# Layer 0 of a graph kernel: gathers in one row through two units of three banks, transposes and codes in one bank

## The chip, the cores and the metric

One Trainium2 chip, one core. The metric is the device time of one execution in microseconds; the median of the runs counts. Five engines work side by side and meet through semaphores: TensorE (PE in the profile, its weight loads PEld), VectorE (DVE), ScalarE (ACT), GpSimd (POOL) and SyncE (SP, which here only issues DMAs). TensorE writes its results to PSUM, eight banks of 512 float32 values in each of 128 partitions; VectorE and ScalarE read them there.

## What is computed

Two layers over a graph of 8192 nodes with 128 features and an adjacency matrix of int32. Layer 0 takes for each node the maximum over its neighbours' features, adds it to the node's own and normalizes. Layer 1 is a graph attention over the result.

```python
def _L0_gnn_ref(X, adj):
    mask = adj != 0
    def body(_, mrows):
        vals = jnp.max(jnp.where(mrows[:, :, None], X[None, :, :], neg), axis=1)
        has_nbr = jnp.any(mrows, axis=1)
        return (None, jnp.where(has_nbr[:, None], vals, 0.0))
    ...
x = _layernorm(x + _L0_gnn_ref(x, adj))
x = _layernorm(x + _L1_gnn_ref(x, L1_gnn_W, L1_gnn_a, adj, 8192))
```

An entry of the matrix is set with a chance of 1/256 and the matrix is made symmetric, so a row has some 64 neighbours among its 8192 columns, and a block of 127 columns mostly holds one or none of them, sometimes several.

## The kernel before

Layer 0 goes over 16 chunks of 512 rows (destination nodes). In a chunk the 8192 columns are cut into 13 groups of 5 blocks of 127 columns (65 blocks, the last group shifted back to end at the last column). Per chunk, group and block:

- SP loads a tile of 128 rows and 635 columns of the matrix (four tiles `t` for a group). ScalarE converts it to bf16 (`convert`: `adj_b`) and makes layer 1's penalty out of it in the same function (`pen_o`, stored by SP).
- TensorE transposes a block (`transposes`, four of 128 x 128 into a half of bank 7, `ps_t`); ScalarE squares it into SBUF (`take_transposed`, signal `t_out`); one matmul with a triangular matrix (`ranks`, bank 6, `ps_c`) gives each neighbour its number within the block; ScalarE takes this code twice, as it is (`code`) and, by a Relu, as the selector of each row's first neighbour (`first`), both from PSUM (`take_code`). This runs two groups ahead of the gathers.
- VectorE turns codes into selectors for the second to fifth neighbour (`select`, one operation for a whole group and one pick). 
- TensorE gathers: with the selector as the moving operand, three matmuls (the features are held as three bf16 parts) put the picked neighbour's features into a bank (`gather`). A step is one pick `k` of 0 to 4 of one group: five gathers into five banks, one for each block of the group. There are 65 steps in a chunk and 1040 in all.
- VectorE keeps the maximum: banks 0 and 1 as pair 0 (`keep_pair`), banks 2 and 3 as pair 1, bank 4 alone (`keep_solo`), each into its own part of `best`. TensorE may fill a pair again when the maximum of the step before was taken (`pair_kept`).

Blocks with more than five neighbours in some row need extra picks. How many rounds each block needs is counted on the fly: the counts in a code's first row go by DMA into one partition each (`move_counts`), ScalarE sums the excess (`sum_excess`), makes a field of four bits of each (`make_fields`), SP moves the five fields to one partition (`move_fields`), and ScalarE packs them into one word (`pack_fields`). TensorE and VectorE load the word at a group's beginning (`read_picks`) and branch on its fields. The first extra of step `k` is gathered at the step's end into bank 5 (`gather_first`, `ps_x`, selector `sel_x`), rounds beyond it in the next step (`gather_more`, selector `sel_y`). VectorE takes the extra's maximum in the next step, behind pair 0 and into pair 0's first bank, and waits before and after it (`keep_extra`).

The order of a step is written out by hand. TensorE: transposes for two groups ahead, pair 0, pair 1, further rounds, rank, single bank, first extra. VectorE: pair 0, extras, a selection (none in step 3), pair 1, single bank. ScalarE: transposed copy, then `convert` with its penalty (in steps 0 to 3), code and first, in step 1 excess sum and fields, in step 3 the pack. At the end of a chunk VectorE merges the five parts of `best` into the result. The loop over chunks is a hardware loop on every engine; the 13 groups are unrolled in it.

Of the kernel before, what the change touches and what calls it, by code (L numbers as in the profile page):

```python
# [5 lines left out]
P = 128  # L6
# [23 lines left out]
FLOOR = -1.0e38  # L30
NO_LOGIT = -1.0e20
# [4 lines left out]
def resnorm_graph_kernel(nc, x, adj, W, a, out):  # L36
# [16 lines left out]
    RANKS = PICKS - 1  # L53

# [4 lines left out]
    with ctx:  # L59
# [29 lines left out]
        best = sb0("best", [P, BLOCKS, CHUNK], F32)  # L89
# [13 lines left out]
        low_g = sb0("low_g", [P, GROUPS, F], F32)  # L103
# [44 lines left out]
        ps_g, ps_x, ps_c = ps[:, 0:BLOCKS, :], ps[:, 5, :], ps[:, 6, :]  # L148
        ps_t = ps[:, 7, :].bitcast(BF16)
# [35 lines left out]
        pair_done = [sem("pair_done0"), sem("pair_done1")]  # L185
        pair_kept = [sem("pair_kept0"), sem("pair_kept1")]
        solo_done = sem("solo_done")
        solo_kept = sem("solo_kept")
# [81 lines left out]
        def _(sp):  # L270
            for s, credit in ((groups_done, 1), (picks_ready, 1), (pair_kept[0], 1), (pair_kept[1], 1),
                              (solo_kept, 1), (maxima_kept, 1), (x_maxed, 1)):
                sp.sem_inc(s, credit)
# [138 lines left out]
        def _(act):  # L412
# [7 lines left out]
            def convert(m, g, t):  # L420
# [4 lines left out]
                               ACT.Sign).then_inc(converted, 1)  # L425
                if not isinstance(m, int) or m > 0:
# [4 lines left out]
            def take_transposed(u, j):  # L431
                act.wait_ge(t_done, u + 1)
                if not isinstance(u, int) or u > 1:
                    act.wait_ge(rank_done, u if j == 0 else u - 1)
                act.activation(adj_t[:, j % 2, :], ps_t[:, (j % 2) * CHUNK:(j % 2 + 1) * CHUNK], ACT.Square  # L435
                               ).then_inc(t_out, 1)

            def take_code(u, g, q):
                act.wait_ge(rank_done, u + 1)
                act.activation(code[:, three_apart[g], q, :], ps_c[:, :], ACT.Copy).then_inc(code_ready, 1)  # L440
                act.activation(first[:, three_apart[g], q, :], ps_c[:, :], ACT.Relu, bias=edge[:, 0:1]  # L441
                               ).then_inc(first_ready, 1)
# [33 lines left out]
            for g in range(2):  # L476
                for t in range(TILES):
                    convert(g, g, t)
                for q in range(BLOCKS):
                    take_transposed(g * BLOCKS + q, g * BLOCKS + q)  # L480
                    high_part(split)
                    take_code(g * BLOCKS + q, g, q)
                    if split > 0:
                        middle_part(split - 1)
                    split += 1
            for t in range(TILES):
                convert(2, 2, t)
            for g in range(split, GROUPS):
# [150 lines left out]
        def _(pe):  # L639
            pe.wait_ge(const_ready, 1)  # L640

            def transposes(u, m, g, q):
# [3 lines left out]
                if not isinstance(u, int) or u > 1:  # L646
                    pe.wait_ge(t_out, u if j == 0 else u - 1)
                h = (j % 2) * CHUNK
                for t in range(TILES):
                    last = pe.transpose(ps_t[:, h + t * P:h + (t + 1) * P], adj_b[:, two_apart[g], t, q, :], ident[:, :])  # L650
                last.then_inc(t_done, 1)

            def ranks(u, g, q):
                j = g * BLOCKS + q
                pe.wait_ge(t_out, u + 1)
                if not isinstance(u, int) or u > 0:
                    pe.wait_ge(code_ready, u)
                    pe.wait_ge(first_ready, u)
                pe.matmul(ps_c[:, :], rank_w[:, :], adj_t[:, j % 2, :], start=True, stop=True  # L659
                          ).then_inc(rank_done, 1)  # L660
# [47 lines left out]
            pe.wait_ge(gone_ready, 3)  # L708
            with pe.Fori(0, CHUNKS) as c:
                for g in range(GROUPS):  # L710
                    m = c * GROUPS + g
                    ga = (g + 2) % GROUPS
                    pe.wait_ge(picks_ready, m + 2)
                    word = read_picks(pe, three_apart[g])
                    for k in range(PICKS):
# [108 lines left out]
        def _(dve):  # L824
# [65 lines left out]
            def keep_pair(b, j, c, p):  # L890
                dve.wait_ge(pair_done[p], b + 1)
                acc, got = best[:, 2 * p:2 * p + 2, :], ps_g[:, 2 * p:2 * p + 2, :]
                if j == 0:
                    dve.wait_ge(maxima_kept, c + 1)
                    dve.tensor_copy(acc, got).then_inc(pair_kept[p], 1)
                else:
                    dve.wait_ge(pair_kept[p], b + 1)
                    dve.tensor_tensor(acc, acc, got, ALU.max).then_inc(pair_kept[p], 1)  # L898

            def keep_solo(b, j, c):  # L900
                dve.wait_ge(solo_done, b + 1)
                if j == 0:
                    dve.tensor_copy(best[:, 4, :], ps_g[:, 4, :]).then_inc(solo_kept, 1)
                else:
                    dve.wait_ge(solo_kept, b + 1)
                    dve.tensor_tensor(best[:, 4, :], best[:, 4, :], ps_g[:, 4, :], ALU.max).then_inc(solo_kept, 1)  # L906
# [5 lines left out]
            def keep_extra(nth, b):  # L912
# [6 lines left out]
            def keep_extras(more, slot, q, b):  # L919
                with dve.If(more > 0):  # L920
                    rounds = rounds_of(dve, more)
                    base = dve.snap(slots, min_val=1, max_val=MAX_SLOTS)
                    with dve.If(rounds > 1):
                        with dve.Fori(1, rounds) as e:
# [5 lines left out]
                            keep_extra(base + e - 1, b)  # L930
                    keep_extra(base + rounds - 1, b)
                    dve.reg_add(slots, slots, rounds)

            select(0, 0, 1)
            with dve.Fori(0, CHUNKS) as c:
                for g in range(GROUPS):
# [3 lines left out]
                    for k in range(PICKS):  # L940
                        j = g * BLOCKS + k
                        b = c * CU + j
# [4 lines left out]
                        keep_pair(b, j, c, 0)  # L947
                        if j > 0:
                            keep_extras(*late, b)
# [6 lines left out]
                        keep_pair(b, j, c, 1)  # L956
                        keep_solo(b, j, c)
                        late = (more, three_apart[g], k)
                        if j == CU - 1:
                            keep_extras(*late, b)  # L960
# [5 lines left out]
                for p in range(2):  # L966
                    dve.wait_ge(pair_kept[p], (c + 1) * CU + 1)
                dve.tensor_tensor(best[:, 0:2, :], best[:, 0:2, :], best[:, 2:4, :], ALU.max).then_inc(maxima_step, 1)
                dve.wait_ge(maxima_step, 2 * c + 1)
                dve.tensor_tensor(best[:, 0, :], best[:, 0, :], best[:, 1, :], ALU.max).then_inc(maxima_step, 1)  # L970
                dve.wait_ge(maxima_step, 2 * c + 2)
# [286 lines left out]
```

## Time and profile before

| | us |
|---|---|
| median of 3 runs | 6734.8 (6734.39 to 6735.8) |
| the profiled execution | 6733.9 |
| its span | 6732.2 |
| TensorE busy | 5782.1 (86%) |
| VectorE busy | 6092.4 (90%) |
| ScalarE busy | 4911.3 (73%) |

All durations below are of the one profiled execution. A row of a timeline has the start and the length in us, the engine, the line, the operation with its output and inputs, and in brackets how long the engine had been idle and what ended that. Equal instructions in a row are merged (x12). A matmul's length holds its whole way through the array; the next one starts long before its end, so distances between starts tell more. Lines by group give the busy time, the mean length in ns, and the idle time just before, with the engine and line that ended it. Layer 0's loop over chunks begins at about 95 us and ends at about 4500.

### The profile page before, as it was taken

How to read it: one execution, taken by the hardware profiler on the slowest of the kernel's cores; microseconds unless marked ns; L12 is line 12 of the kernel's file. 1: busy time of each engine (PE TensorE's matmuls, PEld its weight loads, DVE VectorE, ACT ScalarE, POOL GpSimd, SP SyncE). 2: the span in 40 equal slices, each digit the busy share in tenths (PEclk: the TensorE clock that was granted, in tenths of full speed). 3: DMA queues.
4: the chain of work that ended last, by engine and by line, in shares of the span. 5: the costliest groups of instructions: out<-in, count | busy, mean ns of one | idle time of the engine just before them, and what ended most of it. 6: DMA issues, size and time to landing. Idle time of an engine off the chain costs nothing.

```text
span 6732.2 us, 124150 instructions
## 1 busy us (share of the span) xinstructions
PE 5782.1 (86%) x34108; PEld 3508.1 (52%) x34583; DVE 6092.4 (90%) x7121; ACT 4911.3 (73%) x7980; POOL 5.8 (0%) x34
## 2 busy tenths in 40 slices
PE   4999989999999999999999999985577777777777
PEld 2444434444444444444444444443577777777776
DVE  7999989999999999999999999983999999999997
ACT  6777767767777776777777767662788888888886
POOL 0000000000000000000000000000000000000000
PEclk9999999999999999999999999997788888888888
DMA  4333333333333333333333333321222222222212
GB/s 104 103 95 94 98 82 98 93 91 92 95 92 95 95 93 92 104 95 93 99 95 98 93 92 98 91 78 52 69 69 69 69 68 69 66 71 64 73 62 66
DMA packets 311456, 574.54 MB, mean 85 GB/s; under 512 B 35346, under 2 KB 169190, under 8 KB 310518
## 3 DMA queue, kind: packets, MB, share of 16 engines
q1 hardware_dynamic: 301988, 561.01, 29.5%
q8 instruction: 325, 5.32, 0.3%
q10 hardware_dynamic: 8658, 4.23, 0.3%
q14 instruction: 485, 3.97, 0.2%
HBM read 422.60 MB, written 141.43 MB: 84 GB/s over the span
## 4 chain that ended last, share of the span: by engine, by line
PE 64%; DVE 16%; issue 12%; ACT 5%; DVEq 2%; ACTq 0%; DMA 0%; SPq 0%; another core or an unknown queue 0%
PE ps L667 42%; PE ps L809 10%; DVE best L898 6%; PE ps L801 6%; PE ps L650 3%; PE ps L659 3%; DVE best L915 3%; DVE wts L1123 2%; ACT wts L559 2%; ACT wT L579 2%; ACT pen L565 1%; DVEq L258 0%; DVE sel_all L887 0%; DVEq L964 0%; DVE best L906 0%
## 5 line engine op out<-in xcount | busy, mean ns | idle before, releaser
L667 PE MATMUL ps<-sel_all,parts 128*128 128x512 bf16 x15136 | 3687.0, 382 | 152.9 <-DVE best L898 100.1
L898 DVE TENSOR_TENSOR best<-best,ps 128x1024 f32<-128x1024 f32 x2048 | 2481.2, 1217 | 147.7 <-PE ps L667 123.4
L667 PEld LDWEIGHTS ps<-sel_all,parts 128*128 128x128 bf16 x15600 | 1461.9, 98 | 1806.7 <-DVE best L898 258.4
L440 ACT ACTIVATE code<-ps 128x512 bf16<-128x512 f32 x1050 | 624.1, 594 | 1097.5 <-PE ps L659 999.8
L809 PE MATMUL ps<-hid,wT 128*128 128x128 f32 x8192 | 1086.7, 292 | 43.6 <-ACT wT L579 43.6
L809 PEld LDWEIGHTS ps<-hid,wT 128*128 128x128 f32 x8192 | 1048.7, 208 | 55.4 <-ACT wT L579 55.4
L801 PE MATMUL ps<-identf,wts 128*128 128x128 f32 x4096 | 580.8, 292 | 432.8 <-DVE wts L1123 432.8
L887 DVE TENSOR_SCALAR sel_all<-code,cap_k 128x2560 bf16<-128x2560 bf16 x833 | 734.7, 882 | 59.6 <-DVE best L915 42.9
L801 PEld LDWEIGHTS ps<-identf,wts 128*128 128x128 f32 x4096 | 506.0, 152 | 447.9 <-DVE wts L1123 388.4
L441 ACT ACTIVATE sel_all<-ps,edge 128x512 bf16<-128x512 f32 x1050 | 714.2, 680 | 0.0
L579 ACT ACTIVATE wT<-ps 128x1024 f32<-128x1024 f32 x512 | 518.1, 1028 | 255.7 <-PE ps L809 251.4
L435 ACT ACTIVATE adj_t<-ps 128x512 bf16<-128x512 bf16 x1050 | 614.9, 586 | 115.7 <-PE ps L650 114.9
L906 DVE TENSOR_TENSOR best<-best,ps 128x512 f32<-128x512 f32 x1024 | 697.7, 681 | 0.0
L428 ACT ACTIVATE pen_o<-adj_i,big 128x635 bf16<-128x635 int32 x844 | 693.4, 822 | 0.0
L423 ACT ACTIVATE adj_b<-adj_i 128x635 bf16<-128x635 int32 x844 | 615.6, 729 | 0.0
L565 ACT ACTIVATE pen<-wts,half 128x2048 bf16<-128x2048 f32 x256 | 514.2, 2009 | 126.2 <-DVE dmax L1074 126.2
L1123 DVE SCALAR_TENSOR_TENSOR wts<-wts,col 128x2048 f32<-128x2048 f32 x256 | 600.7, 2346 | 2.3
L1074 DVE CUSTOM_DVE_ANT_0 wts<-wts,pen 128x2048 f32<-128x2048 f32 x256 | 586.1, 2290 | 10.8 <-DVE wts L1059 1.5
L650 PEld LDWEIGHTS ps<-ident,adj_b 128*128 128x128 bf16 x4200 | 322.8, 99 | 363.9 <-issue 99.1
L572 ACT ACTIVATE wts<-wts,col 128x2048 f32<-128x2048 f32 x256 | 511.8, 1999 | 0.0
L650 PE MATMUL ps<-ident,adj_b 128*128 128x128 bf16 x4200 | 410.8, 221 | 105.7 <-issue 70.9
L1059 DVE SCALAR_TENSOR_TENSOR wts<-dcol,s_all,dlow 128x2048 f32<-128x2048 f32 x192 | 450.2, 2345 | 0.2 <-DVE dlow L1048 0.2
(136 smaller groups left out, 2799.3 us busy)
## 6 DMA issues: line engine op xcount, KB each, us to landing
adj_i<-in_adj SPq DMA_DIRECT2D x848, 317.5 KB, 3.3
pen_scratch<-pen_o SPq DMA_DIRECT2D x844, 158.8 KB, 3.3
pen<-pen_scratch SPq DMA_DIRECT2D x256, 512.0 KB, 4.3
m_x<-in_x SPq DMA_DIRECT2D x16, 256.0 KB, 2.7
dcol<-d_scratch SPq DMA_DIRECT2D x1, 4096.0 KB, 12.3
out_x<-x_all SPq DMA_DIRECT2D x4, 1024.0 KB, 7.5
x_all<-in_x ACTq DMA_DIRECT2D x13, 280.0 KB, 5.2
counts<-code SPq DMA_DIRECT2D x209, 5.0 KB
```

Of the source, the lines that this page charges most:

```text
L428: act.activation(pen_o[:, t, :], adj_i[:, t, :], ACT.Relu, bias=big[:, 0:1], scale=-BIG).then_inc(pen_made, 1)
L440: act.activation(code[:, three_apart[g], q, :], ps_c[:, :], ACT.Copy).then_inc(code_ready, 1)
L441: act.activation(first[:, three_apart[g], q, :], ps_c[:, :], ACT.Relu, bias=edge[:, 0:1]).then_inc(first_ready, 1)
L579: act.activation(wT[:, j % 2, :], ps[:, 2 * ring[j]:2 * ring[j] + 2, :].rearrange("p a b -> p (a b)"), ACT.Copy).then_inc(turned_out, 1)
L650: last = pe.transpose(ps_t[:, h + t * P:h + (t + 1) * P], adj_b[:, two_apart[g], t, q, :], ident[:, :])
L667: last = pe.matmul(dst, parts[:, part, blk, :], picked, start=(part == 0), stop=(part == 2))
L801: last = pe.transpose(ps[:, 2 * ring[j] + i // 4, (i % 4) * P:(i % 4 + 1) * P], wts[:, par, b * P:(b + 1) * P], identf[:, :])
L809: last = pe.matmul(po[par], wT[:, j % 2, i * P:(i + 1) * P], hid[:, b, :], start=(b == 0), stop=(b == NT - 1))
L887: dve.tensor_scalar(sel[:, k - 1, :, :], code[:, three_apart[g], :, :], cap_k[:, k:k + 1], 128.0 - k, ALU.min, ALU.is_equal).then_inc(sel_ ...
L898: dve.tensor_tensor(acc, acc, got, ALU.max).then_inc(pair_kept[p], 1)
L906: dve.tensor_tensor(best[:, 4, :], best[:, 4, :], ps_g[:, 4, :], ALU.max).then_inc(solo_kept, 1)
L1123: dve.scalar_tensor_tensor(w, w, col[:, par, 4:5], w, ALU.is_ge, ALU.mult).then_inc(thr_done, 1)
```

## The change

- The five gathers of a step, step after step, form one row of 325 banks in a chunk. It is cut into units of three banks (107 of them), then one of two and two of one (`unit_sizes`). Even units use banks 0 to 2, odd ones banks 3 to 5. TensorE waits at a unit's first bank until VectorE has taken the unit before the last (`unit_kept`), and signals at its last bank (`unit_done`). VectorE takes a unit in one operation (`keep_unit`) into one of two accumulators of three banks. In a step it takes the first unit that ends there, then the extras, the selection, and the other units that end there (`ends_in`).
- Extras use bank 6 and have an accumulator of their own, `best_x`, which is set to the least float at each chunk's end. The waits on the pair and behind the maximum are gone.
- Transposes and codes share bank 7: a transpose waits for the previous code (`code_ready`). `rank` comes behind the third gather of a step, further rounds behind the fourth.
- ScalarE makes the penalty apart from the conversion, one step later and between code and first (`penalize`); first is made from the code in SBUF (`take_first`); the pack comes in step 2.
- SP issues the fields' transfer behind the first tile's load and penalty store, not the second's.
- TensorE reads the picks' word for the next group in a group's last step and holds it in a register.
- The merge at a chunk's end has five operations and a fill in place of three operations.

```diff
-        ps_g, ps_x, ps_c = ps[:, 0:BLOCKS, :], ps[:, 5, :], ps[:, 6, :]
-        ps_t = ps[:, 7, :].bitcast(BF16)
+        ps_g, ps_x = [ps[:, 0:TRIPLE, :], ps[:, TRIPLE:2 * TRIPLE, :]], ps[:, 6, :]
+        ps_c, ps_t = ps[:, 7, :], ps[:, 7, :].bitcast(BF16)[:, 0:CHUNK]
...
-                        if t == 1:
+                        if t == 0:
                             move_fields(m + 1)
...
+            def take_first(u, g, q):
+                act.wait_ge(code_ready, u + 1)
+                act.activation(first[:, three_apart[g], q, :], code[:, three_apart[g], q, :], ACT.Relu,
+                               bias=edge[:, 0:1]).then_inc(first_ready, 1)
...
                         take_code(b + 2 * BLOCKS, ga, k)
+                        if k > 0:
+                            penalize(m + 3, gb, k - 1)
+                        take_first(b + 2 * BLOCKS, ga, k)
                         if k == 1:
                             sum_excess(m + 1)
                             make_fields(m + 1)
-                        if k == 3:
+                        if k == 2:
                             pack_fields(m + 1, three_apart[(g + 1) % GROUPS])
...
-                if not isinstance(u, int) or u > 1:
-                    pe.wait_ge(t_out, u if j == 0 else u - 1)
+                if not isinstance(u, int) or u > 0:
+                    pe.wait_ge(code_ready, u)
...
-                        for p in range(2):
-                            pe.wait_ge(pair_kept[p], b + 1)
-                            for q in (2 * p, 2 * p + 1):
-                                last = gather(ps_g[:, q, :], g * BLOCKS + q, picked[:, q, :])
-                            last.then_inc(pair_done[p], 1)
-                        if j > 0:
-                            gather_more(*late)
-                        ranks(b + 2 * BLOCKS, ga, k)
-                        pe.wait_ge(solo_kept, b + 1)
-                        gather(ps_g[:, 4, :], g * BLOCKS + 4, picked[:, 4, :]).then_inc(solo_done, 1)
+                        for q in range(BLOCKS):
+                            i, e = place_of[j * BLOCKS + q]
+                            if e == 0:
+                                pe.wait_ge(unit_kept[i % 2], c * (UNITS // 2) + i // 2 + 1)
+                            last = gather(ps_g[i % 2][:, e, :], g * BLOCKS + q, picked[:, q, :])
+                            if e == unit_sizes[i] - 1:
+                                last.then_inc(unit_done[i % 2], 1)
+                            if q == 1 and k == PICKS - 1:
+                                pe.wait_ge(picks_ready, m + 3)
+                                pe.reg_mov(held, read_picks(pe, three_apart[(g + 1) % GROUPS]))
+                            if q == 2:
+                                ranks(b + 2 * BLOCKS, ga, k)
+                            if q == 3 and j > 0:
+                                gather_more(*late)
...
+            def keep_unit(i, c):
+                par, size, nth = i % 2, unit_sizes[i], i // 2
+                acc, got = best[:, par, 0:size, :], ps_g[par][:, 0:size, :]
+                dve.wait_ge(unit_done[par], c * (UNITS // 2) + nth + 1)
...
+                    dve.wait_ge(unit_kept[par], c * (UNITS // 2) + nth + 1)
+                    dve.tensor_tensor(acc, acc, got, ALU.max).then_inc(unit_kept[par], 1)
...
                 dve.wait_ge(x_gathered, nth)
-                dve.wait_ge(pair_kept[0], b + 2)
-                dve.tensor_tensor(best[:, 0, :], best[:, 0, :], ps_x[:, :], ALU.max).then_inc(x_maxed, 1)
-                dve.wait_ge(x_maxed, nth + 1)
+                dve.wait_ge(x_maxed, nth)
                 carry(dve)
+                dve.tensor_tensor(best_x[:, :], best_x[:, :], ps_x[:, :], ALU.max).then_inc(x_maxed, 1)
...
-                        keep_pair(b, j, c, 0)
+                        keep_unit(ends_in[j][0], c)
...
-                        keep_pair(b, j, c, 1)
-                        keep_solo(b, j, c)
+                        for i in ends_in[j][1:]:
+                            keep_unit(i, c)
```

## Rows read from the trace of the kernel before

**Rows 1.** Windows of the whole core: busy us (x count) per engine, clock, DMA, GB/s.

```profile
95.00:4500.00 4405.00, 4108.68 (x21286) 1922.66 (x21757) 4037.38 (x4636) 3160.43 (x6031) 0.00 (x0) 0.99 0.35 94
```

**Rows 2.** Timelines of TensorE, then VectorE, in one plain step.

```profile
2081.68 0.39 PE L650 MATMUL ps<-ident,adj_b 128*128 128x128 bf16 x4
...
2084.49 0.38 PE L659 MATMUL ps<-adj_t,rank_w 128*128 128x512 bf16 x1
...
2085.36 0.39 PE L650 MATMUL ps<-ident,adj_b 128*128 128x128 bf16 x4
...
2083.40 1.22 DVE L898 TENSOR_TENSOR best<-best,ps 128x1024 f32<-128x1024 f32 x1 [0.49 <-PE ps L667]
2084.54 0.88 DVE L887 TENSOR_SCALAR sel_all<-code,cap_k 128x2560 bf16<-128x2560 bf16 x1
2085.34 1.21 DVE L898 TENSOR_TENSOR best<-best,ps 128x1024 f32<-128x1024 f32 x1
2086.47 0.68 DVE L906 TENSOR_TENSOR best<-best,ps 128x512 f32<-128x512 f32 x1
2087.06 0.35 DVE L909 TENSOR_SCALAR sel_x<-code,cap_k 128x512 bf16<-128x512 bf16 x1
```

**Rows 3.** The same timelines where an extra pick falls: VectorE, then TensorE.

```profile
2054.43 1.22 DVE L898 TENSOR_TENSOR best<-best,ps 128x1024 f32<-128x1024 f32 x1
2055.68 0.69 DVE L915 TENSOR_TENSOR best<-best,ps 128x512 f32<-128x512 f32 x1
2056.61 0.89 DVE L887 TENSOR_SCALAR sel_all<-code,cap_k 128x2560 bf16<-128x2560 bf16 x1 [0.24 <-DVE best L915]
2057.41 1.21 DVE L898 TENSOR_TENSOR best<-best,ps 128x1024 f32<-128x1024 f32 x1
...
2058.68 1.47 PE L667 MATMUL ps<-sel_all,parts 128*128 128x512 bf16 x6 [0.61 <-DVE best L898]
```

**Rows 4.** Who waited for whom, on TensorE: us in total, times, longest.

```profile
PE ps L667 <- DVE best L898: 100.1, 144, 1.1
PE ps L667 <- DVE best L915: 76.3, 67, 1.5
...
PE ps L667 <- DVE best L895: 28.4, 27, 2.9
```

**Rows 5.** Groups of instructions by line, kept apart by shape.

```profile
L898 DVE TENSOR_TENSOR best<-best,ps 128x1024 f32<-128x1024 f32 x2048 | 2481.2, 1217 | 147.7 <-PE ps L667 123.4 <-DVE best L915 14.3
...
L915 DVE TENSOR_TENSOR best<-best,ps 128x512 f32<-128x512 f32 x321 | 220.0, 685 | 60.5 <-PE ps L667 52.5 <-remote 1.0
```

**Rows 6.** Timeline of all engines around an excess sum: rank and ScalarE.

```profile
2005.74 0.38 PE L659 MATMUL ps<-adj_t,rank_w 128*128 128x512 bf16 x1
...
2006.15 0.60 ACT L440 ACTIVATE code<-ps 128x512 bf16<-128x512 f32 x1 [0.62 <-PE ps L659]
...
2008.43 0.57 ACT L435 ACTIVATE adj_t<-ps 128x512 bf16<-128x512 bf16 x1
...
2009.42 0.38 PE L659 MATMUL ps<-adj_t,rank_w 128*128 128x512 bf16 x1
...
2009.53 0.81 ACT L428 ACTIVATE pen_o<-adj_i,big 128x635 bf16<-128x635 int32 x1
...
2010.24 0.57 ACT L440 ACTIVATE code<-ps 128x512 bf16<-128x512 f32 x1
```

**Rows 7.** Timeline of all engines at a chunk's end.

```profile
2036.79 0.81 PE L667 MATMUL ps<-sel_all,parts 128*128 128x512 bf16 x3
...
2038.54 0.68 DVE L906 TENSOR_TENSOR best<-best,ps 128x512 f32<-128x512 f32 x1
...
2041.24 0.69 DVE L973 TENSOR_TENSOR x_all<-best 128x512 f32 x1 [0.16 <-DVE best L970]
...
2046.68 1.22 DVE L895 COPY best<-ps 128x1024 f32<-128x1024 f32 x1 [4.74 <-issue]
...
2049.89 1.47 PE L667 MATMUL ps<-sel_all,parts 128*128 128x512 bf16 x6 [0.46 <-DVE best L895]
```

More of the change, by code:

```diff
@@ L30 @@
 FLOOR = -1.0e38
+LEAST = -3.4028234663852886e38
 NO_LOGIT = -1.0e20
@@ L53, in resnorm_graph_kernel @@
     RANKS = PICKS - 1
+    TRIPLE = 3
+    unit_sizes = [TRIPLE] * ((NBLK * PICKS - 4) // TRIPLE) + [2, 1, 1]
+    UNITS = len(unit_sizes)
+    assert sum(unit_sizes) == NBLK * PICKS and UNITS % 2 == 0
+    place_of = [(i, e) for i in range(UNITS) for e in range(unit_sizes[i])]
+    ends_in = [[i for n, (i, e) in enumerate(place_of) if n // BLOCKS == j and e == unit_sizes[i] - 1]
+               for j in range(NBLK)]
     d_dram = nc.dram_tensor("d_scratch", (1, N), F32, kind="Internal").ap()
@@ L88, in resnorm_graph_kernel @@
         sel_y = sb0("sel_y", [P, CHUNK], BF16)
-        best = sb0("best", [P, BLOCKS, CHUNK], F32)
+        best = sb0("best", [P, 2, TRIPLE, CHUNK], F32)
+        best_x = sb0("best_x", [P, CHUNK], F32)
         pen_o = sb0("pen_o", [P, TILES, GCOLS], BF16)
@@ L102, in resnorm_graph_kernel @@
         picks = sb0("picks", [1, 4, 1], I32)
-        low_g = sb0("low_g", [P, GROUPS, F], F32)
+        low_g = best.rearrange("p s e n -> p (s e n)")[:, 0:GROUPS * F].rearrange("p (g f) -> p g f", f=F)
         low_p = sb0("low_p", [P, F], F32)
@@ L270, in _ @@
         def _(sp):
-            for s, credit in ((groups_done, 1), (picks_ready, 1), (pair_kept[0], 1), (pair_kept[1], 1),
-                              (solo_kept, 1), (maxima_kept, 1), (x_maxed, 1)):
+            for s, credit in ((groups_done, 1), (picks_ready, 1), (unit_kept[0], 1), (unit_kept[1], 1),
+                              (maxima_kept, 1), (x_maxed, 1)):
                 sp.sem_inc(s, credit)
@@ L655, in ranks @@
                 pe.wait_ge(t_out, u + 1)
[L656 to L660, printed above, removed]
+                pe.matmul(ps_c, rank_w[:, :], adj_t[:, j % 2, :], start=True, stop=True).then_inc(rank_done, 1)
             slots = pe.alloc_register("pe_slots")
@@ L708, in _ @@
             pe.wait_ge(gone_ready, 3)
+            held = pe.alloc_register("pe_word")
+            pe.wait_ge(picks_ready, 2)
+            pe.reg_mov(held, read_picks(pe, three_apart[0]))
             with pe.Fori(0, CHUNKS) as c:
@@ L712, in _ @@
                     ga = (g + 2) % GROUPS
-                    pe.wait_ge(picks_ready, m + 2)
-                    word = read_picks(pe, three_apart[g])
+                    word = pe.snap(held, min_val=0, max_val=2 ** (FIELD * BLOCKS) - 1)
                     for k in range(PICKS):
@@ L929, in keep_extras @@
                                               ALU.min, ALU.is_equal).then_inc(x_sel, 1)
-                            keep_extra(base + e - 1, b)
-                    keep_extra(base + rounds - 1, b)
+                            keep_extra(base + e - 1)
+                    keep_extra(base + rounds - 1)
                     dve.reg_add(slots, slots, rounds)
+            dve.memset(best_x[:, :], LEAST).then_inc(maxima_step, 1)
+            dve.wait_ge(maxima_step, 1)
             select(0, 0, 1)
@@ L946, in _ @@
                                 select_first(three_apart[g], 0)
-                        keep_pair(b, j, c, 0)
+                        keep_unit(ends_in[j][0], c)
                         if j > 0:
-                            keep_extras(*late, b)
+                            keep_extras(*late)
                             if k == 0:
@@ L965, in _ @@
                                 select_first(three_apart[g], k + 1)
[L966 to L971, printed above, removed]
-                dve.wait_ge(solo_kept, (c + 1) * CU + 1)
-                dve.tensor_tensor(nodes[:, bass.ds(c * CHUNK, CHUNK)], best[:, 0, :], best[:, 4, :], ALU.max
+                for par in range(2):
+                    dve.wait_ge(unit_kept[par], (c + 1) * (UNITS // 2) + 1)
+                both = best[:, 0, :, :]
+                dve.tensor_tensor(both, both, best[:, 1, :, :], ALU.max).then_inc(maxima_step, 1)
+                dve.wait_ge(maxima_step, 4 * c + 2)
+                dve.tensor_tensor(best[:, 0, 2, :], best[:, 0, 2, :], best_x[:, :], ALU.max).then_inc(maxima_step, 1)
+                dve.tensor_tensor(best[:, 0, 0, :], best[:, 0, 0, :], best[:, 0, 1, :], ALU.max
+                                  ).then_inc(maxima_step, 1)
+                dve.wait_ge(maxima_step, 4 * c + 3)
+                dve.memset(best_x[:, :], LEAST).then_inc(maxima_step, 1)
+                dve.wait_ge(maxima_step, 4 * c + 5)
+                dve.tensor_tensor(nodes[:, bass.ds(c * CHUNK, CHUNK)], best[:, 0, 0, :], best[:, 0, 2, :], ALU.max
                                   ).then_inc(maxima_kept, 1)
```

43 lines of the change are left out of this document (14 added, 29 removed).

## The prediction

> **What bounds the kernel now.** I read the stages first, then a plain step on its two busiest engines, then who waits for whom. The windows show that the stage which the change touches, the loop over chunks of layer 0 (95 to 4500 us), is 4405 us long, with TensorE 93% busy, VectorE 92% and a granted clock of 0.99 (the 2.4 GHz level) [rows 1]. Two engines at over nine tenths say that neither alone sets the pace. A step (one pick of one group) stands in the timelines. On TensorE it lasts 2085.36 - 2081.68 = 3.68 us [rows 2]. Rank and the three gathers behind it take 2085.36 - 2084.49 = 0.87, some 0.216 us each, so 16 matmuls take 3.46 and the four transposes the remaining 0.22. Nothing is idle there. On VectorE I count by starts, since operations overlap a little: a pair holds the engine 1.13 us, a selection 0.80, the single bank 0.59, taken as 0.60 [rows 2]. Four steps of five have a selection, so a plain step holds VectorE 2 x 1.13 + 0.60 + 0.64 = 3.50 us: TensorE leads by 0.18. An extra pick turns this round: TensorE pays three matmuls, 0.65, while VectorE pays 1.25 + 0.93 - 1.13 = 1.05, since the extra maximum waits for its pair and the selection for the maximum [rows 3]. So TensorE then waits about 0.6 for a pair. All such waits come to 100.1 us in 144 places, the waits in extra rounds to 76.3, those at a chunk's beginning to 28.4 [rows 4]. These 205 us, and the seam between chunks, are what a better hand-off could return; the 16 matmuls of a step are not touched.
>
> **The units.** A chunk's 325 banks are taken by 107 triples, a pair and two singles: 110 operations for 195. A pair's mean is 1.217 [rows 5], a single bank takes 0.68 [rows 2], so a bank more is 0.537 and a triple 1.75 long; by starts it is 0.60 + 2 x 0.533 = 1.67. A step needs five thirds of that, 2.78, for 2.86 before. VectorE thus gains 0.08 a step, 85 us over 1040 steps, but TensorE was the later one in plain steps, so it is worth nothing there by itself.
>
> What decides is when a unit comes free. Before, a pair's banks were filled in 1.3 us and drained in 1.2, and wanted again 3.68 after the last filling began. Two units of three banks are filled in 1.94 (plus transposes or rank) and drained in 1.75, within 4.41 on average. I work this out, for three steps (15 banks, five units), times from the first step's transposes. The distance from the last matmul's passing to VectorE's start is 0.20 (six gathers after 2081.68 + 0.22 end at 2083.20, the pair starts at 2083.40) [rows 2], that from VectorE's end to TensorE 0.06 (a pair ends at 2057.41 + 1.21; TensorE goes on at 2058.68) [rows 3].
> Units are full at 2.17, 4.55, 6.70, 8.87, 11.03; the third, fourth and fifth begin to fill at 4.55, 6.70, 8.87. VectorE starts unit one at 2.37, the selection at 4.03, unit two at 4.82 (free at 6.64, in time for 6.70), the next selection at 6.49 and unit three at 7.28, which is free at 7.28 + 1.75 + 0.06 = 9.09, when unit five wanted it at 8.87: TensorE waits 0.22. The rest has room. With no selection in the first of the three steps the wait is 0.15, with none in the second it is zero.
> The same hand count gives 0.75 for a lone extra in the kernel before, where the trace has 0.61 [rows 3] and a mean of 100.1 / 144 = 0.70 [rows 4]; it errs a little high.
>
> **Extras.** Their own accumulator drops both waits on VectorE: 0.60 instead of 1.05. By the hand count a lone extra now costs TensorE 0.75, 0.72 or 0.75 by where it falls among the three steps, for the 0.75 before: coarser units give back what the shorter extra saves. I take -10 us (of 100.1), with 0 and -100 as bounds. Rounds beyond the first (67, 76.3 us) [rows 4] still go gather, maximum, gather, on one bank; I take 0, and -0.45 x 67 = -30 at best.
>
> **ScalarE and the shared bank.** Transposes and codes now share a bank, so transposes wait for the previous code. Code starts 0.41 after its rank matmul (2006.15 for 2005.74) [rows 6] and takes 0.60, so it frees the bank about 1.07 after rank began; the next transposes are due 0.22 + 2 x 0.65 = 1.51 after it. The 0.44 between hides this wait, unless ScalarE is late. There it is late: in the step with the excess sum, its chain from code to the next transposed copy took 2008.43 + 0.57 - 2006.15 = 2.85, and rank came at 3.27 (2009.42) [rows 6]. The change puts a penalty inside that chain, 2010.24 - 2009.53 = 0.71 [rows 6]. Copy is then ready at 3.56 + 0.06 for a rank due at 3.27: 0.35 lost once a group, and the two gathers behind rank wait with it. In 208 groups that is 73 us; an extra in between, or a hand-off wait, covers it in part. I take 42, with 0 and 73 as bounds. Such a pause in turn spares hand-off waits: of five periods in three groups two keep theirs (0.15 + 0.22), 69 x 0.37 = 25 us; 0 and 347 x 0.16 = 56 as bounds.
> The first-pick tile is now made from the code in SBUF, not from PSUM; I give it the old price, for want of a row. The Trainium skill (VectorE: DVE Perf Modes, The TRN2 errata) charges ScalarE 224 fixed cycles from SBUF for 172 from PSUM; that would be an estimated 0.04 us more in this chain, 9 us in all; no run here isolates it.
>
> **Moved steps.** The fields' transfer leaves SP's queue behind one tile's load and penalty store instead of two; pack moves a step earlier. Fields are ready about 3.1 after code, pack now comes some 6 after it: a transfer that takes under 2.9 is hidden, else ScalarE stands still with the transposed copy behind it. I take 0. SP has nothing due behind that wait but the second tile's load, wanted a group later. TensorE reads the picks in the last step of the group before, where queued gathers hide it; at the seam this brings TensorE back under 1 us earlier, but there it then waits for VectorE, so 0.
>
> **The seam.** After a chunk VectorE merges, jumps back and copies the first unit. Let 0 be the last gather's end, 2036.79 + 3 x 0.216 = 2037.44. Before, the single bank starts at 1.10, the last merge at 3.80, the first copy at 9.24, and TensorE's second pair of the second step at 12.45 [rows 7]. Now a pair and two singles follow the last triple and a selection, so the last single starts at 1.59 and ends at 2.27. The merges are 1.75 + 0.60 + 0.69, then a fill of 512 elements (no row; between nothing and a single bank's 0.68, I take 0.5) and three hand-overs: last merge at 6.1, that is 2.3 later, and the first copy at 11.5. It is 1.75 long, so the second step's second gather starts at 13.35; four matmul groups later the fourth unit waits for the second copy, behind a selection, until 15.8; the step ends at 16.5. Before, it ended at 12.45 + 2.16 = 14.6. 1.9 x 16 = +30 us; 0 and 40 as bounds.
>
> **Sum.** 25 + 42 - 10 + 30 = +87, taken as +90 on the profiled execution's 6733.9 us: 6824. That execution is 0.9 below the median of the runs, which is less than any term. Layer 1 and the start stay as they are.
>
> **Rivals.** (1) Faster: VectorE's relief reaches the end. If a unit is free only 0.25 us sooner than I count, hand-off waits vanish and the extras' 100 us and 30 of the rounds return, while the seam stays: 6734 - 130 + 30 = 6634. For it speaks VectorE's load: with 321 extras in 1040 steps [rows 5], 0.31 each, it held 3.50 + 0.31 x 1.3 = 3.90 against TensorE's 3.88 before, and 3.67 now. Against it speaks the hand count, which met the rows of before. The Trainium skill (VectorE: DVE Perf Modes, The TRN2 errata) has a rule for this outcome: a fixed cost per instruction that one large tile pays once and many small ones each time. The pair and the single bank agree (2 x 0.68 - 1.217 = 0.14 us is left at no length) [rows 2, 5]. Decisive is the wait of 0.22 in the hand count.
> (2) Nothing measurable: half of the extras' waits returns and pays for ScalarE and the seam; 6734 - 50 - 15 + 25 + 12 + 30 = 6736. That also is what a hand-off would give that changes nothing but its form.
> (3) Slower still: ScalarE's late copy is not covered and drives the shared bank's loop, since a late code then holds the next transposes: 73 + 56 + 40, and 10 for ends of groups with extra rounds, where the code waits for VectorE: 6734 + 179 = 6913.
>
> **How the numbers follow.** The forecast has 0.49 (its own range 6765 to 6880), rival 1 0.29, rival 2 0.12, rival 3 0.10. About 0.2%, 13.5 us, is what a measurement of this kernel can tell from no change; the edges of rivals 1 and 2 overlap, so faster has 0.30, same 0.11, slower 0.59. The range goes from 6645, which takes in most of rival 1 with the seam at its worst, to 6900.
>
> **What will show it.** TensorE's waits for the triples should be many and short (0.2) with some of 0.75, and rank should wait for the transposed copy in one step of five, 0.35 each; VectorE's busy share in the loop should fall; the first copy of a chunk should start 11.5 us after the last gather. I am wrong if TensorE's steps after extras are 3.68 long, if no rank waits for ScalarE, or if pack waits for the fields' transfer.

## The result and the profile after

| | us |
|---|---|
| before, median of 4 runs | 6735.3 |
| changed kernel, median of 4 runs | 6811.3 (6806.8 to 6815.3) |
| ratio to before, 95% interval | 1.0112 (1.0097 to 1.0127) |
| its profiled execution, span | 6815.3, 6813.6 |

The change costs 76 us; 6824 was forecast, 90 more than before. The page's busy times and the two groups that answer to [rows 5] (columns as there):

```profile
PE 5862.0 (86%) x34583; PEld 3502.5 (51%) x34583; DVE 6034.2 (89%) x5794; ACT 4996.5 (73%) x7980; POOL 5.8 (0%) x34
...
L919 DVE TENSOR_TENSOR best<-best,ps 128x1536 f32<-128x1536 f32 x1680 | 2934.4, 1752 | 350.1 <-PE ps L681 331.4
...
L929 DVE TENSOR_TENSOR best_x<-best_x,ps 128x512 f32<-128x512 f32 x321 | 218.8, 682 | 59.7 <-PE ps L681 59.5
```

VectorE has 1327 operations and 58 us less to do, and yet the kernel is slower. A triple takes 1.752 us, as worked out. In front of its triples VectorE now stands idle for 350 us, where it was 148 in front of the pairs [rows 5]: it waits for TensorE more, not less. TensorE's own waits, the rows that answer to [rows 4]:

```profile
PE ps L681 <- DVE best L919: 85.2, 143, 2.9
PE ps L681 <- DVE best_x L929: 83.6, 69, 2.0
...
PE ps L674 <- ACT adj_t L446: 34.2, 95, 1.3
```

The third line is new in the loop: rank waits for ScalarE's transposed copy. (Some 10 us of it lie ahead of the loop, as 14 did before.) Short waits are partly hidden in this view, since a matmul is shown as 0.38 long and the next one may start 0.16 before its end; distances between starts show them whole. TensorE's timeline over some steps, the first and last lines being ranks whose copy comes behind an excess sum on ScalarE:

```profile
1401.60 0.39 PE L674 MATMUL ps<-adj_t,rank_w 128*128 128x512 bf16 x1 [0.23 <-ACT adj_t L446]
...
1413.49 0.38 PE L674 MATMUL ps<-adj_t,rank_w 128*128 128x512 bf16 x1
1414.23 1.47 PE L681 MATMUL ps<-sel_all,parts 128*128 128x512 bf16 x6 [0.37 <-DVE best L919]
1415.54 0.39 PE L668 MATMUL ps<-ident,adj_b 128*128 128x128 bf16 x4
1415.76 2.10 PE L681 MATMUL ps<-sel_all,parts 128*128 128x512 bf16 x9
1417.70 0.38 PE L674 MATMUL ps<-adj_t,rank_w 128*128 128x512 bf16 x1
1417.92 1.46 PE L681 MATMUL ps<-sel_all,parts 128*128 128x512 bf16 x6
1419.21 0.39 PE L668 MATMUL ps<-ident,adj_b 128*128 128x128 bf16 x4
1419.44 2.26 PE L681 MATMUL ps<-sel_all,parts 128*128 128x512 bf16 x9
1421.77 0.39 PE L674 MATMUL ps<-adj_t,rank_w 128*128 128x512 bf16 x1
```

Nine gathers without a wait bring rank 1.94 after the first (1415.76 to 1417.70). From 1419.44 it is 2.33: 0.39 lost, a hand-off among the gathers (2.26 long instead of 2.10) and the copy together. The gathers behind rank at 1413.49 come 0.74 later instead of 0.22: 0.52 for a unit that an extra had made late.

Taken over the whole trace, the distance of a matmul from the one before it, less its 0.216, gives the wait. The first gather of the fifth unit in five (third bank of the third step) waits in 119 of 181 places with no extra or further round in the two steps before, median 0.23, 24 us together. That of the fourth unit (last bank of the second step), which the hand count had free, waits in 20 of 176 such places, median 0.19, under 4 us. Rank, behind the excess sum, waits in 121 of 208 places, median 0.39, 43 us in all.

The time from one rank to the next, less 3.68 and less 0.216 for each extra matmul, gives what a step loses. Summed over the chunk loop of both profiled executions, beside the forecast's terms:

| us lost | before | changed | difference | forecast |
|---|---|---|---|---|
| no extra in the three steps before | 0 | 45 | +45 | 25 + 42 |
| behind a first extra alone | 114 | 111 | -4 | -10 |
| around further rounds | 141 | 158 | +17 | 0 |
| the two steps across each seam | 117 | 136 | +19 | 30 |
| sum | 372 | 449 | +77 | +87 |

Some waits of the first row's kinds also fall into the second and third.

The seam, on all engines (lines that answer to [rows 7]):

```profile
2069.57 0.82 PE L681 MATMUL ps<-sel_all,parts 128*128 128x512 bf16 x3 [1.11 <-DVE best L919]
2070.43 0.69 DVE L919 TENSOR_TENSOR best<-best,ps 128x512 f32<-128x512 f32 x1 [0.32 <-PE ps L681]
...
2074.86 0.61 PE L668 MATMUL ps<-ident,adj_b 128*128 128x128 bf16 x4 [4.47 <-issue]
...
2075.00 0.69 DVE L990 TENSOR_TENSOR x_all<-best 128x512 f32 x1 [0.16 <-DVE best_x L988]
...
2075.26 4.05 PE L681 MATMUL ps<-sel_all,parts 128*128 128x512 bf16 x9
2079.09 0.44 PE L674 MATMUL ps<-adj_t,rank_w 128*128 128x512 bf16 x1
...
2079.43 1.76 DVE L916 COPY best<-ps 128x1536 f32<-128x1536 f32 x1 [3.74 <-PE ps L681]
```

The last gather ends at 2069.57 + 3 x 0.216 = 2070.22. The last merge starts 4.8 later, TensorE's next transposes 4.6 (3.6 before), and the first copy 9.2, but it is TensorE that this copy waits for. Its first unit is slow to fill: nine gathers take 3.83 (2075.26 to 2079.09) instead of 1.94. TensorE had been idle for 4.47, and from 2074.8 to 2077.8 the granted clock is 0.50 (the 1.2 GHz level), where it was 1.00 from 2060 to 2070. The kernel before loses about as much there: twelve gathers in 4.29 (2041.26 to 2045.55) instead of 2.59.

### The profile page after: what moved, and what is told of

It is laid out like the page before. It is cut to its first block, busy times and chain, and to the rows that moved or that the text cites. A ratio compares the mean times of both kernels' runs of the same rounds, so it can differ in the third digit from the quotient of the medians.

```text
span 6813.6 us, 120589 instructions
## 1 busy us (share of the span) xinstructions
PE 5862.0 (86%) x34583; PEld 3502.5 (51%) x34583; DVE 6034.2 (89%) x5794; ACT 4996.5 (73%) x7980; POOL 5.8 (0%) x34
## 4 chain that ended last, share of the span: by engine, by line
PE 58%; issue 15%; DVE 15%; ACT 9%; DVEq 3%; ACTq 1%; DMA 0%; SPq 0%
PE ps L681 36%; PE ps L829 10%; DVE best L919 6%; PE ps L821 6%; PE ps L674 3%; PE ps L668 2%; DVE wts L1140 2%; ACT wts L578 2%; ACT wT L598 2%; DVE best_x L929 2%; DVE sel_all L907 1%; ACT pen_o L439 1%; ACT excess L459 1%; ACT code L450 1%; ACT adj_t L446 1%
## 5 line engine op out<-in xcount | busy, mean ns | idle before, releaser
L681 PE MATMUL ps<-sel_all,parts 128*128 128x512 bf16 x15600 | 3801.3, 382 | 96.2 <-DVE best L919 85.2
L919 DVE TENSOR_TENSOR best<-best,ps 128x1536 f32<-128x1536 f32 x1728 | 2974.4, 1727 | 356.3 <-PE ps L681 337.5
L454 ACT ACTIVATE sel_all<-code,edge 128x512 bf16<-128x512 bf16 x1050 | 748.0, 712 | 7.0
L674 PE MATMUL ps<-adj_t,rank_w 128*128 128x512 bf16 x1050 | 403.5, 384 | 34.7 <-ACT adj_t L446 34.2
```

Source lines behind the costliest of these rows:

```text
L454: act.activation(first[:, three_apart[g], q, :], code[:, three_apart[g], q, :], ACT.Relu, bias=edge[:, 0:1]).then_inc(first_ready, 1)
L681: last = pe.matmul(dst, parts[:, part, blk, :], picked, start=(part == 0), stop=(part == 2))
L919: dve.tensor_tensor(acc, acc, got, ALU.max).then_inc(unit_kept[par], 1)
```

## Experiments

Each kernel was timed beside the kernel before, whose medians in the two series were 6734.9 and 6736.2. Where one is compared with the changed kernel, 6811.3 is meant.

### Penalties out of ScalarE's chain, and the chain made longer

`a_pen`:

```diff
                             convert(m + 3, gb, k)
+                            penalize(m + 3, gb, k)
...
-                        if k > 0:
-                            penalize(m + 3, gb, k - 1)
```

> The changed kernel with one part undone: each tile's penalty is made right behind its conversion again, so that it no longer stands between code and first. Theory 1 (hand-off and ScalarE wait beside each other and partly for each other): rank's waits for the transposed copy in the step with the excess sum, 49 us in the changed kernel, go; but the pauses no longer spare hand-off waits, so that the third bank's waits in the step with the excess sum grow by 20 to 30; the kernel gets 10 to 30 us faster than the changed one, about 6790. Theory 2 (the ScalarE wait is on the path by itself): the whole 49 us and more come back, about 6760 or less. Theory 3 (ScalarE never mattered, TensorE would have waited for VectorE anyway): within 8 us of the changed kernel, 6811.

Measured: 6790.3, 21 us faster than the changed kernel (ratio to before 1.0083, 1.0066 to 1.0100). TensorE's waits:

```profile
PE ps L680 <- DVE best L918: 91.0, 159, 2.9
PE ps L680 <- DVE best_x L928: 83.5, 67, 2.2
...
PE ps L673 <- ACT adj_t L446: 9.6, 9, 1.3
```

Rank's waits are gone (what is left lies ahead of the loop), and the waits for triples grow from 143 to 159. By distances between starts, in steps without further rounds and off the seams: rank's waits fall from 43 to 4 us, those of the gathers behind rank grow from 68 to 79, and those of the transposes for the code, which now comes behind a penalty, from 3 to 12. The gathers ahead of rank stay at 75, so the third bank's waits, which were to grow by 20 to 30, do not. So rank's 43 us give back 21, within the first theory's 10 to 30: the pauses had in part been standing in for other waits. Of the difference in the profiled executions 7 us lie at the seams, where TensorE's branch to the next chunk takes 3.6 us (median) instead of 4.1.

`a_dose`, one more operation in the same chain:

```diff
                 act.wait_ge(counts_moved, 16 * (m + 1))
...
+                act.activation(spare[:, :], counts[:, :], ACT.Relu, bias=edge[0:BLOCKS, 1:2], scale=-1.0
+                               ).then_inc(spare_made, 1)
```

> The changed kernel with one more operation of ScalarE of 0.7 us (0.61 by starts) in the step with the excess sum, ahead of it, written to a spare tile that nobody reads. If the chain code, penalty, first, excess, transposed copy, rank is on the path in most groups, 208 groups lose 0.61 each less what extras and hand-off waits cover: 90 to 125 us, about 6915. If it is covered by VectorE's lateness: under 25 us, 6811 to 6836.

Measured: 6887.8, 76.5 us slower than the changed kernel (ratio to before 1.0228, 1.0211 to 1.0245).

```profile
PE ps L680 <- ACT adj_t L448: 114.0, 173, 1.3
...
PE ps L687 <- DVE best L925: 77.6, 133, 2.9
```

From rank to rank, the step in which rank waits for this chain is 4.68 us in the median where no extra falls, after 4.07 in the changed kernel (1417.70 to 1421.77 above): all of the 0.61 is on the path there. Over 208 groups that would be 127; 76 remain, since extras cover some and, by starts, the other waits of steps without further rounds fall by 17 us. That is under the 90 to 125 that I gave, and far over the 25 of the other theory.

### The same two sizes of unit in either order

`a_32` and `a_23`; the merges at a chunk's end take the banks that each accumulator has:

```diff
-    unit_sizes = [TRIPLE] * ((NBLK * PICKS - 4) // TRIPLE) + [2, 1, 1]
+    unit_sizes = [TRIPLE, 2] * NBLK        # a_32
+    unit_sizes = [2, TRIPLE] * NBLK        # a_23
```

> The changed kernel with units of three and two banks in turn (130 operations of VectorE in a chunk for 110), everything else as it is, and the merge at a chunk's end over the banks that each accumulator has. By the hand count a unit of three, filled in 1.94, is free again 2.01 later, and is wanted 3.68 after its filling began: 0.27 to 0.28 of wait in each plain step, none in steps with an extra, and these waits cover those of rank: within 30 us of the changed kernel, 6811. If VectorE's number of operations and its load decide: 20 more in a chunk, 0.03 a step at most, 6811 to 6845. (This one alone doesn't tell them apart; it stands beside the next.)

> As the run before, but with units of two and three banks in turn: the same number and sizes of operations, the same banks, only the order within a step. Hand-off theory: a unit of three is now filled in 2.16, since rank falls into its filling, and is free 2.01 later, so that 4.17 is the shortest step: 0.49 of wait in each plain step, 0.2 in steps with an extra, and rank's waits for ScalarE come on top: about 250 us slower than the changed kernel, 7060. If load or number of operations decide: the same as the run before.

Measured: 7006.9 (ratio 1.0405, 1.0387 to 1.0422) and 7050.6 (1.0473, 1.0455 to 1.0490). The second is close to the hand count's 7060. Its plain steps on TensorE:

```profile
2091.44 0.82 PE L681 MATMUL ps<-sel_all,parts 128*128 128x512 bf16 x3 [0.33 <-DVE best L919]
2092.09 0.38 PE L674 MATMUL ps<-adj_t,rank_w 128*128 128x512 bf16 x1
...
2095.62 0.82 PE L681 MATMUL ps<-sel_all,parts 128*128 128x512 bf16 x3 [0.33 <-DVE best L919]
2096.28 0.38 PE L674 MATMUL ps<-adj_t,rank_w 128*128 128x512 bf16 x1
```

2096.28 - 2092.09 = 4.19, where 4.17 was worked out from fill and drain. Twenty operations more in a chunk, at 0.14 us of cost at no length, would be 45 us at most, not 240; a unit that is not free in time can cost that.

The first I had wrong by 196 us: I set its waits equal to those of the changed kernel. Its plain steps, TensorE and VectorE:

```profile
1070.54 0.39 PE L668 MATMUL ps<-ident,adj_b 128*128 128x128 bf16 x4
1071.13 2.10 PE L681 MATMUL ps<-sel_all,parts 128*128 128x512 bf16 x9 [0.20 <-DVE best L919]
1073.07 0.38 PE L674 MATMUL ps<-adj_t,rank_w 128*128 128x512 bf16 x1
...
1069.23 1.75 DVE L919 TENSOR_TENSOR best<-best,ps 128x1536 f32<-128x1536 f32 x1 [1.38 <-PE ps L681]
1070.90 0.88 DVE L907 TENSOR_SCALAR sel_all<-code,cap_k 128x2560 bf16<-128x2560 bf16 x1
```

VectorE's triple ends at 1070.98, but TensorE goes on at 1071.13, 0.15 later and not 0.06. Here the wait stands on a step's first gather, which also waits for its selector: in the trace an instruction of its own takes the unit's semaphore, until 1071.07, ahead of the weight load at 1071.10. So a step is 4.04 (median of plain steps), not 3.95. (Where a line shows eight gathers ahead of rank instead of nine, as in 480 of this run's 1040 steps, the trace has lost a record, mostly the first gather's; there TensorE seems to go on 0.36 after VectorE, one matmul too late.)

From rank to rank, plain steps take 143 us more than in the changed kernel. Of this, 0.09 in some 730 steps is 65; about 60 follow from the count itself, since 0.27 in each of them is 196 us, where the changed kernel's plain steps lose 135. Steps with an extra between the two ranks, which I had free of waits, cost 13 more, further rounds 27, the seams 12. The run was to show a difference of 250 us beside its twin, and shows 44. What speaks against VectorE's load is that both orders are far slower than the changed kernel.

### The extras' accumulator alone

`b_own`, the kernel before with `best_x`:

```diff
                 dve.wait_ge(x_gathered, nth)
-                dve.wait_ge(pair_kept[0], b + 2)
-                dve.tensor_tensor(best[:, 0, :], best[:, 0, :], ps_x[:, :], ALU.max).then_inc(x_maxed, 1)
-                dve.wait_ge(x_maxed, nth + 1)
+                dve.wait_ge(x_maxed, nth)
                 carry(dve)
+                dve.tensor_tensor(best_x[:, :], best_x[:, :], ps_x[:, :], ALU.max).then_inc(x_maxed, 1)
```

> The kernel before with one part of the change: extras have an accumulator of their own, without the wait on the pair and behind the maximum (low_g lies in the memory of best; the merge at a chunk's end has one maximum and one fill more). Hand count with five banks: a lone extra leaves TensorE waiting 0.33 instead of 0.75, so about half of the 100 us come back, and 20 to 30 of the further rounds' 76; the longer merge costs up to 1.3 a chunk: 30 to 60 us faster than before, 6675 to 6705. If VectorE's relief reaches the end whole (rival 1 of the prediction): about 100 us faster, 6635. If extras are set by the hand-off alone: within 13 us of before.

Measured: 6643.4, 93 us faster than before (ratio 0.9865, 0.9848 to 0.9881): outside the 30 to 60 that I gave, and near the 100 of rival 1.

```profile
PE ps L669 <- DVE best_x L918: 74.6, 67, 1.5
...
PE ps L669 <- DVE best L900: 28.2, 144, 0.5
```

In this view 144 waits that cost 100.1 us [rows 4] have become 144 that cost 28.2, and further rounds keep their 75. But the view hides a part of each wait. The wait of 0.61 in [rows 3] follows on this line:

```profile
2056.61 1.46 PE L667 MATMUL ps<-sel_all,parts 128*128 128x512 bf16 x6
```

Without a wait the next gather would start at 2056.61 + 6 x 0.216 = 2057.91; it starts at 2058.68, 0.77 later. Counted so, 28 first extras with no other extra near cost TensorE 0.79 us in the median in the kernel before and 0.34 here, where the hand count gave 0.75 and 0.33: it does not err on the high side. What I had too low is their sum: by steps, first extras give back 70 us instead of some 50, and steps around further rounds 17. And the longer merge, taken at up to 1.3 a chunk, costs nothing (the seams are 3 us shorter in all). So VectorE's relief does reach the end when the buffers let it: this is what rival 1 counted on.

### Three units of two banks

`p3`, the changed kernel in the same six banks; the merges at a chunk's end take the three accumulators:

```diff
-    unit_sizes = [TRIPLE] * ((NBLK * PICKS - 4) // TRIPLE) + [2, 1, 1]
+    unit_sizes = [2] * 160 + [1] * 5
+    BUFS = 3
...
-        best = sb0("best", [P, 2, TRIPLE, CHUNK], F32)
+        best = sb0("best", [P, BUFS, 2, CHUNK], F32)
...
-        ps_g, ps_x = [ps[:, 0:TRIPLE, :], ps[:, TRIPLE:2 * TRIPLE, :]], ps[:, 6, :]
+        ps_g, ps_x = [ps[:, 2 * i:2 * i + 2, :] for i in range(BUFS)], ps[:, 6, :]
...
-                par, size, nth = i % 2, unit_sizes[i], i // 2
+                par, size, nth = i % BUFS, unit_sizes[i], i // BUFS
```

`p3_pen` is the same with the edit of `a_pen`.

> The changed kernel with three units of two banks in place of two of three (160 pairs and five singles, 165 operations of VectorE in a chunk for 110; three accumulators of two banks; one maximum more in the merge), the shared bank and ScalarE's order as they are. Hand-off theory: a unit is filled in 1.3 to 1.5 and drained in 1.2, and is wanted again 4.4 after its filling began, 1.5 later than it is free, so that neither a selection nor an extra between two units is felt: the gathers' waits in the changed kernel (145 us, and 36 of the first extras) mostly go, rank's waits for ScalarE stay or grow to 60: 100 to 160 us faster than the changed kernel, 6650 to 6710. If VectorE's load decides: 55 operations more at 0.066 each are 58 us in all, so 6811 to 6870.

> The run before, with each penalty made right behind its conversion again. With three units nothing stands in for the wait of rank: it comes back whole, 40 to 65 us faster than the run before (20 in the kernel with two units). If ScalarE's pauses were shielding VectorE here too: 10 to 25. Beside the kernel before, 6735: faster by 70 or more if both hand counts hold.

Measured: 6644.7 (ratio 0.9866, 0.9849 to 0.9882) and 6589.3 (0.9786, 0.9770 to 0.9803). Waits of TensorE in the first, then in the second:

```profile
PE ps L682 <- DVE best_x L930: 49.2, 52, 1.4
PE ps L675 <- ACT adj_t L447: 48.5, 159, 1.3
...
PE ps L682 <- DVE best L920: 14.8, 26, 2.3
```

```profile
PE ps L681 <- DVE best_x L929: 50.8, 53, 1.4
PE ps L681 <- DVE best L919: 15.1, 26, 2.3
...
PE ps L674 <- ACT adj_t L447: 9.6, 9, 1.3
```

The first beats the changed kernel by 167 us with 55 more VectorE operations in each chunk, a little more than I gave; the second wins 55 more, within what I gave, and is 2.1% faster than the kernel before. Plain steps are 3.68 again, rank to rank, and steps with an extra 4.32; in the first, the step in which rank waits is 4.07. But rank's wait does not come back whole, and the 55 are not all its own. Of 68 us (by starts) 63 go, and 18 return as waits of the transposes for the code, 0.13 in one step of five: bank 7 is shared, and the code now comes behind the penalty. So the steps give some 40 us in the profiled executions. The other 18 lie at the seams, where TensorE's branch takes 3.5 us in the second and 4.9 in the first.

### The short units elsewhere

`a_tail`:

```diff
-    unit_sizes = [TRIPLE] * ((NBLK * PICKS - 4) // TRIPLE) + [2, 1, 1]
+    unit_sizes = [TRIPLE] * 2 + [2, 1, 1] + [TRIPLE] * 105
```

> The changed kernel with its short units (two, one, one) near a chunk's beginning, so that a chunk ends on units of three. Theory: in the changed kernel TensorE's jump to the next chunk starts late, because its last two gathers wait for units just before them; now nothing waits there, the distance from the last gather's end to the next transposes falls from 4.6 to about 2.7, but VectorE drains a whole unit after the end and its first copy, at about 10, becomes the late one: 0 to 20 us faster than the changed kernel, 6790 to 6811. If the jump itself is longer in the changed program, the distance stays near 4.6 and the time goes up by 5 to 20.

Measured: 6832.8, 21 us slower than the changed kernel (ratio to before 1.0141, 1.0124 to 1.0158), where I gave 0 to 20 faster, or 5 to 20 slower if the distance stayed near 4.6. The mechanism that I gave is half there: over the 15 seams the branch back starts in the median 0.89 us ahead of the last gather's end, as before (1.09), where in the changed kernel it starts 0.24 behind it. But the branch itself took 4.8 us here, 4.1 in the changed kernel and 3.6 before, so the distance to the next transposes only falls to 4.2; and VectorE's first copy comes at 10.7 and holds TensorE in the second step, whose end lies 18.1 after the last gather for 14.9 in the changed kernel (medians). Why the branch takes 3.5 to 4.9 us in these programs is open; none of the runs tells.

## Why the prediction was right, point by point

**The direction and the time** came out (6811 for 6824), by the mechanism it named: a unit of three in two buffers is free too late, and ScalarE's copy too. VectorE's busy share in the loop falls as announced, from 92% to 89% (3977 of 4483 us); the first copy's 11.5 us after the last gather is the sign that failed. That the sum is so close is in part luck: by the table above, hand-off and ScalarE's chain cost 22 us less in plain steps than the 67 taken and the seams 11 less than the 30, while extras and further rounds cost 23 more than the -10.

**The plain hand-off** was right in place and size: 0.22 worked out for the fifth unit's filling, 0.23 measured in its place, 24 us for the 25 taken, and 4.17 against 4.19 in the run that made this wait larger. The 0.06 from VectorE's end to TensorE holds within a step and is 0.15 in `a_32`, where the waiting gather is a step's first; in the changed kernel no unit that waits begins there, so the sum was not hurt.

**ScalarE's chain**: 0.35 worked out, 0.39 measured; 42 taken, 43 us measured as waits of rank. Its price on the end is smaller: 21 us when undone, half of the term, some of it at the seams. The text had allowed for cover by extras and hand-off waits, but for too little of it.

**Extras**: -10 net is the term that was least well founded. At a first extra it held: 0.79 us in the median before and 0.75 in the changed kernel (28 with no other extra near), where 0.75 and 0.72 to 0.75 were worked out. The prediction took its own count as a little high because it read the row's 0.61 as the whole wait, which is 0.77. Further rounds were taken at nothing, and steps around them lose 17 us more; no run isolates why.

The net also hides two large parts. The accumulator alone gives 93 us (`b_own`), and the two coarse units cost 201 us against three fine ones (`a_pen` against `p3_pen`, both without ScalarE's wait: 6790.3 - 6589.3); by steps, some 100 of these lie behind first extras, 61 around further rounds, 24 at the seams and only 17 in plain steps. With -54 for what else separates `p3_pen` from `b_own`, and +21 for ScalarE's chain, this is -93 - 54 + 201 + 21 = +75, the measured 76. I had set the first two off against each other at the level of one lone extra, and the difference came out near zero plus 25 for plain steps. The four are steps along a row of kernels and so add up by construction; another order of steps would share them out otherwise (ScalarE's chain is 55 between `p3` and `p3_pen`), and the -54 has no experiment of its own.

**The seam**: +30 was too much and for the wrong reason. VectorE's last merge starts 4.8 after the last gather, not 6.1: the last single was to start 1.59 after that gather, but starts 0.21 after it, since the gather itself had waited 1.11 for the unit before the last. From there to the last merge it is 4.57, as worked out (4.5). The first copy comes at 9.2, not 11.5, and finds TensorE not ready; the slower clock behind a seam was in no term. I had TensorE back under 1 us sooner, since it no longer reads the picks there. That part is seen: from the branch's end to the next transposes it is 0.29 instead of 1.23 (medians). But the branch starts 1.3 later, behind the waits of the last single units, and takes 4.1 instead of 3.6, so TensorE comes back 1.0 later (4.6 for 3.6). In steps, the two across a seam take 16.6 us from rank to rank in the mean, for 15.3 before: 1.3 a seam, 21 us.

**Moved steps**: but for TensorE's earlier return, nothing was seen, as counted. Pack waits for the fields' transfer once, ahead of the loop (1.8 us, as before).

**Rival 1** failed for the stated reason, units that are not free in time (0.22 in plain steps, 0.75 at an extra), and with other units its time nearly came: `p3` has 6644.7 for 6634. The fixed cost that the Trainium skill names (VectorE: DVE Perf Modes, The TRN2 errata) is there: 58 us of busy time were saved by fewer operations. It did not decide: `p3` pays the cost 165 times a chunk instead of 110, and is 167 us faster. The dearer SBUF source for the first-pick tile is there too, 0.71 us an operation for 0.68; no run separates what it does.

## What to carry to other kernels

Before merging drains of PSUM into larger ones, count for each buffer: fill, hand-over, whatever stands ahead of the drain on its engine, drain, hand-over, and compare with when the buffer is wanted again; two large buffers lost some 0.2 us in most third plain steps and 0.75 at a lone extra, where three smaller ones in the same six banks lost almost none (0.04 at a lone extra in `p3_pen`). Fewer operations on an engine that waits were worth nothing here, while taking a dependency off one that is late (an accumulator of its own) was worth 93 us. In a chain that feeds a due instruction, keep work that nobody awaits behind it: a penalty of 0.7 us that was moved in between cost 21 us here and some 40 in the steps of the kernel with three units. And read waits on TensorE by distances between starts: the view's idle time before a matmul is 0.16 us short.

## What the runs showed of the hardware

A gather of TensorE that waits within a step for a unit goes on 0.06 us after VectorE's maximum has ended (329 places in the changed kernel, 499 in `a_23`). In `a_32`, where a step's first gather waits for a unit and also has a wait for its selector, it goes on 0.15 after it. TensorE's jump back over the unrolled loop body took 3.6 us in the kernel before and 3.5 to 4.9 in its variants (medians of 15 seams each). Behind this idle time, 4.47 us long in the seam shown, gathers start 0.43 apart instead of 0.216, at a granted clock of 0.50.
